# Inverse roots of the heads' mean squares: twelve VectorE operations against one GpSimd power operation

## The edit

The guess and the three Newton rounds are gone from VectorE. GpSimd raises the 40 mean squares of a partition (2 token tiles times 20 heads) to the power -0.5 in one operation. The mean squares and the inverse roots get two buffers each. `squares` of batch b+2 now stands at k = 9 of slot b (that of batch 1 at k = 3 of slot 0), and GpSimd's `head_rms(b + 2)` at the end of its work for slot b, behind scatters, gathers and layer-norm roots; `rotate` stays at k = 5 of the slot before its batch's and waits for it.

```diff
-PREP = steps(SQUARES=1, SUMS=1, MS=1, RMS_GUESS=3, RMS_INV=NEWTON, RG=1, ...
+PREP = steps(SQUARES=1, SUMS=1, MS=1, RG=1, ...
...
-        mhalf = sb("mhalf", [P, T])
+        mhalf = sb("mhalf", [P, T * QKH])
...
-        ms = sb("ms", [P, T * QKH])
-        rinv = sb("rinv", [P, T * QKH])
+        ms = [sb(f"ms{i}", [P, T * QKH]) for i in range(2)]
+        rinv = [sb(f"rinv{i}", [P, T * QKH]) for i in range(2)]
...
         def _(pool):
...
+            def head_rms(b):
+                pool.wait_ge(prep_step, at(b, PREP_STEPS, PREP["MS"]))
+                nc.gpsimd.tensor_tensor(rinv[pair(b)][:], ms[pair(b)][:], mhalf[:], ALU.pow).then_inc(rms_inv, 1)
...
             layer_rstd(0)
+            head_rms(0)
             for n in ROWS[0]:
                 layer_rstd(n)
+            head_rms(1)
...
                 for n in ROWS[b + 1]:
                     layer_rstd(n)
+                if b + 2 < NB:
+                    head_rms(b + 2)
...
         def _(dve):
...
-            def rsqrt(b, y, v, t0, t1, base):
...
-            def head_rms(b):
-                dve.wait_ge(prep_step, at(b, PREP_STEPS, PREP["MS"]))
-                rsqrt(b, rinv[:], ms[:], rt0[:], rt1[:], PREP["MS"])
...
             def rotate(b):
-                dve.wait_ge(prep_step, at(b, PREP_STEPS, PREP["RMS_INV"]))
-                dve.tensor_tensor(rg[:], rinv[:], qmul[:].rearrange("p t h -> p (t h)"), ALU.mult).then_inc(prep_step, 1)
+                dve.wait_ge(rms_inv, at(b, 1, 1))
+                dve.tensor_tensor(rg[:], rinv[pair(b)][:], qmul[:].rearrange("p t h -> p (t h)"), ALU.mult).then_inc(prep_step, 1)
...
             def prepare(b, k):
-                if k == (3 if b == 1 else 1):
-                    squares(b)
-                if k == (4 if b == 1 else 2):
-                    head_rms(b)
...
             def seq(b):
...
                     if b < LAST:
                         prepare(b + 1, k)
+                    if (b, k) == (0, 3):
+                        squares(1)
+                    if k == 9 and b + 2 < NB:
+                        squares(b + 2)
                     routing(b, k)
...
             squares(0)
-            head_rms(0)
             rotate(0)
```

More of the change, by code:

```diff
@@ L39 @@
 TINY_MAX = 2.0 ** -40
-RSQRT_MAGIC = 0x5F3759DF
 GAIN_LIMIT = 8.0
@@ L43 @@
 NEG = -1.0e30
-NEWTON = 3 * 3
 def steps(**counts):
@@ L54 @@
 TOPS = steps(TOP=T, LDIFF=1, INDEX=T, TOPF=1, HOT=1)
-PREP = steps(SQUARES=1, SUMS=1, MS=1, RMS_GUESS=3, RMS_INV=NEWTON, RG=1, XR=1, ROT=3, KF=1, K_HIGH=1, KP=1, QF=T,
+PREP = steps(SQUARES=1, SUMS=1, MS=1, RG=1, XR=1, ROT=3, KF=1, K_HIGH=1, KP=1, QF=T,
              Q_HIGH=1, QP=1, DEN=2, GATE0=2, GATE1=1)
@@ L229, in moe_attention_kernel @@
         iota8 = sb("iota8", [P, NE])
-        rt0 = sb("rt0", [P, T * QKH])
-        rt1 = sb("rt1", [P, T * QKH])
         stats = sb("stats", [P, T, 6])
-        mhalf = sb("mhalf", [P, T])
+        mhalf = sb("mhalf", [P, T * QKH])
         mv = sb("mv", [P, 4, T, 2])
@@ L342, in moe_attention_kernel @@
         ln_rstd = sem("ln_rstd")
+        rms_inv = sem("rms_inv")
         xn_step = sem("xn_step")
@@ L792, in layer_rstd @@
                 pool.wait_ge(stat_step, at(n, STAT_STEPS, STAT["VAR"]))
-                nc.gpsimd.tensor_tensor(rstd[:, n % 4], vare[:, n % 4], mhalf[:], ALU.pow).then_inc(ln_rstd, 1)
+                nc.gpsimd.tensor_tensor(rstd[:, n % 4], vare[:, n % 4], mhalf[:, 0:T], ALU.pow).then_inc(ln_rstd, 1)
+            def head_rms(b):
+                pool.wait_ge(prep_step, at(b, PREP_STEPS, PREP["MS"]))
+                nc.gpsimd.tensor_tensor(rinv[pair(b)][:], ms[pair(b)][:], mhalf[:], ALU.pow).then_inc(rms_inv, 1)
             def scatter(n):
@@ L1037, in squares @@
                 dve.wait_ge(prep_step, at(b, PREP_STEPS, PREP["SQUARES"]))
-                dve.tensor_reduce(ms[:], sq[:].rearrange("p t (h e) -> p (t h) e", e=HD), AX.X, ALU.add).then_inc(prep_step, 1)
+                dve.tensor_reduce(ms[pair(b)][:], sq[:].rearrange("p t (h e) -> p (t h) e", e=HD), AX.X, ALU.add).then_inc(prep_step, 1)
                 dve.wait_ge(prep_step, at(b, PREP_STEPS, PREP["SUMS"]))
-                dve.tensor_scalar(ms[:], ms[:], 1.0 / HD, RMS_EPS, ALU.mult, ALU.add).then_inc(prep_step, 1)
-            def head_rms(b):
-                dve.wait_ge(prep_step, at(b, PREP_STEPS, PREP["MS"]))
-                rsqrt(b, rinv[:], ms[:], rt0[:], rt1[:], PREP["MS"])
+                dve.tensor_scalar(ms[pair(b)][:], ms[pair(b)][:], 1.0 / HD, RMS_EPS, ALU.mult, ALU.add).then_inc(prep_step, 1)
             def gates(b):
```

## The program it belongs to

```python
xn = _layernorm(x)
q = (xn @ Wq.T)   # 16 heads of 8
k = (xn @ Wk.T)   # 4 heads of 8
def _rms_norm(x):
    eps = jnp.finfo(x.dtype).eps
    return x * jax.lax.rsqrt(jnp.mean(x * x, axis=-1, keepdims=True) + eps)
q = _apply_rotary(_rms_norm(q), cos, sin) * q_gain
k = _apply_rotary(_rms_norm(k), cos, sin)
...               # causal attention on both halves of q and k, then @ Wo.T
x = x + attention + experts(xn)
```

## The kernel as it stood

| what | value |
|---|---|
| median time | 918.1 us |
| the profiled execution | 917.5 us, span 915.7 us |
| mean granted TensorE clock | 0.948 |
| TensorE busy (matmul) | 773.9 us, 85% |
| VectorE busy | 684.2 us, 75%, 2632 instructions |
| ScalarE busy | 493.5 us, 54% |
| GpSimd busy | 284.2 us, 31%, 295 instructions |
| chain that ended last, by engine | VectorE 36%, TensorE 36%, GpSimd 11%, issue 11% |

### Its profile

How to read it: one execution, slowest core, us unless ns; L and a number is a source line. 1 busy time by engine, 2 the same in 40 slices (tenths; PEclk the granted TensorE clock), 3 DMA queues, 4 the chain that set the end, 5 groups by cost and what they waited for, 6 DMA issues and landing times.

```text
span 915.7 us, 28290 instructions
## 1 busy us (share of the span) xinstructions
PE 773.9 (85%) x10776; PEld 440.8 (48%) x10776; DVE 684.2 (75%) x2632; ACT 493.5 (54%) x767; POOL 284.2 (31%) x295
## 2 busy tenths in 40 slices
PE   2477588979999979888998888999999999999881
PEld 1134244545555545545555555555555555555440
DVE  4588877878888877877778887677677777766743
ACT  0245255545555545545665554566566666666660
POOL 0000660047000617640121120776453220000575
PEclk9689799999999999999999999899999999999995
DMA  6600217644222424423432333453554443332132
GB/s 185 198 1 2 97 66 237 192 156 148 102 102 89 141 100 150 150 86 132 137 117 102 101 118 107 145 172 114 190 163 140 146 139 129 133 129 71 54 84 62
DMA packets 112623, 111.95 MB, mean 122 GB/s; under 512 B 13265, under 2 KB 87137, under 8 KB 112225
## 3 DMA queue, kind: packets, MB, share of 16 engines
q1 hardware_dynamic: 104290, 93.27, 30.2%
q0 software_dynamic: 8192, 16.79, 6.2%
HBM read 25.85 MB, written 33.04 MB: 64 GB/s over the span
## 4 chain that ended last, share of the span: by engine, by line
DVE 36%; PE 36%; POOL 11%; issue 11%; ACT 2%; DMA 2%; SPq 1%; POOLq 0%; DVEq 0%; ACTq 0%
PE pvbank L612 9%; POOL x_slots L806 7%; PE sbank L548 6%; PE sbank L557 5%; POOL yg L821 4%; PE misc L486 3%; DVE hl L1174 2%; DVE partial L1160 2%; PE misc L525 2%; PE ybank L649 2%; DVE proj L1014 2%; DVE pvs L1133 2%; PE ybank L624 2%; DVE y_sb L1169 2%; DVE rt L926 1%
## 5 line engine op out<-in xcount | busy, mean ns | idle before, releaser
L731 ACT ACTIVATE probs<-sbank 128x1024 f32<-128x1024 f32 x384 | 391.0, 1019 | 83.8 <-PE sbank L557 82.8
L612 PE MATMUL pvbank<-probs,vw 128*32 128x128 f32 x6144 | 253.6, 284 | 2.9 <-ACT probs L731 1.2
L821 POOL DMA_INDIRECT yg<-y_slots,pos_i x128 | 122.3, 956 | 198.8 <-DMA y_slots<-y_sb 113.4
L612 PEld LDWEIGHTS pvbank<-probs,vw 128*32 128x32 f32 x6144 | 147.4, 110 | 63.8 <-issue 28.2
L741 ACT ACTIVATE hh<-hbank 128x256 f16<-128x256 f32 x156 | 59.8, 383 | 205.2 <-PE hbank L637 205.2
L548 PE MATMUL sbank<-idb,negb 64*128 64x256 bf16 (+1 forms) x768 | 154.2, 322 | 5.4 <-issue 5.4
L806 POOL DMA_INDIRECT x_slots<-xhl,pos_i x128 | 127.9, 999 | 98.1 <-DVE pos_i L999 60.7
L557 PE MATMUL sbank<-qT,kpad 32*128 32x512 f16 x768 | 152.0, 393 | 0.0
L793 POOL TENSOR_TENSOR rstd<-vare,mhalf 128x2 f32<-128x2 f32 x32 | 22.4, 702 | 326.5 <-DVE vare L914 326.2
L736 ACT ACTIVATE xgT<-ybank 128x256 f16<-128x256 f16 x156 | 59.8, 383 | 85.5 <-PE ybank L624 81.8
L1169 DVE SCALAR_TENSOR_TENSOR y_sb<-ybank,y_scale,wst 128x128 f32<-128x128 f32 x156 | 54.1, 346 | 48.9 <-PE ybank L651 47.4
(11 more groups left out here) (155 smaller groups left out, 1088.7 us busy)
## 6 DMA issues: line engine op xcount, KB each, us to landing
wst<-wpack SPq DMA_DIRECT2D x156, 320.0 KB
xg<-x_slots SPq DMA_DIRECT2D x156, 64.0 KB
y_slots<-y_sb SPq DMA_DIRECT2D x156, 64.0 KB
x_slots<-zeros_h SPq DMA_DIRECT2D x2, 3264.0 KB, 14.6
out_y<-partial SPq DMA_DIRECT2D x32, 128.0 KB
x_slots<-xhl,pos_i POOLq DMA_INDIRECT x128, 2.3
yg<-y_slots,pos_i POOLq DMA_INDIRECT x128
x_slots<-zeros_h SPq DMA_DIRECT2D x1, 1984.0 KB, 12.1
```

The source lines that it names most:

```text
L612: last = pe.matmul(strip[:, P:S] if kb else every_other(strip, odd), vw[pair(b)][:, (kb * GF + gf) * 32:(kb * GF + gf + 1) * 32], probs[u ...
L731: nc.scalar.activation(dst[:], src[:], ACT.Exp).then_inc(probs_ready, 1)
L821: pool.indirect_dma_start(yg[n % YG][:, t, k, :], None, y_slots[g], bass.IndirectOffsetOnAxis(ap=pos_i[:, k, c:c + 1], axis=0))\
```

## A guess before measuring

VectorE was taken to bound the kernel where the change acts: two thirds of at most 58 us over eighteen slots, 39 us, plus 4 us from the last fourteen; 918 less 43 is 875 us, between 858 and 897.

## On the chip

New time over old: 1.0093, so slower.

The kernel became slower: 928.64 us (927.73 to 929.01, five runs) against 920.18 us for the kernel before in the same comparison, a ratio of 1.0093 with a 95% interval of 1.0072 to 1.0115. The profiled execution took 927.99 us, its span is 926.2 us against 915.7, and the mean granted TensorE clock 0.928 against 0.948.

A forecast was written before the change was run, and what follows sets the result against it.

The forecast's parts named there:

- I take one to three microseconds for forty columns: GpSimd's power operation on forty columns: one to three microseconds, started most of a slot before it is needed.
- GpSimd has room: GpSimd in a slot of some 26 us: four batches of scatters take about 20 us, leaving room for the power operation.
- VectorE bounds the front of a slot, and the rounds and squares lie on its chain: Slots with layer-norm work: waits run on VectorE some ten microseconds; guess and rounds hold 2.3 us, with squares about 3.2 us.
- TensorE takes over before all is won: TensorE, over 90% busy from 200 us on, becomes the bound; only two thirds of at most 58 us, 39 us, is won.
- Two thirds of 58 us: Eighteen slots with layer-norm work: about 3.2 us leave the path in each, at most 58 us; 39 us counted as gain.
- 4 us of the late slots: Last fourteen slots: little VectorE work is left and TensorE sets the pace; 0.3 us gained each, 4 us.
- The way to a slower kernel: Forty-column power costs about 14 us, layer-norm roots come late, nine scatter slots lose some 7 us each: about 938 us; slower 0.07.

## Review

### Why the prediction was wrong

The forecast was 875 us, a gain of 43 us; the kernel lost about 8 us (928.64 against 920.18). The main cause is the length of the power operation and what stands behind it: it takes 6.8 us on 40 columns, and nine of its 32 calls stand where they hold up scatters, gathers or the start of the program, which TensorE or VectorE then waits for. With all 32 cut to two columns the kernel took 886.5 us, with those nine alone cut 887.25 us, and with only the other 23 cut 927.49 us: the nine cost 41 us. In the forecast's sum this term stood at nothing.

**The step that failed: "I take one to three microseconds for forty columns", and with it "GpSimd has room".** The trace of the kernel before had only the two-column form, 0.70 us. From 2 to 40 columns the time grows by 6.1 us, 0.16 us a column. The room was counted wrongly as well: the forecast set about 20 us of scatters against a slot of some 26 us (a slot is the stretch of one batch's attention), and in the changed kernel four batches of scatters, a layer-norm root and the power took 28.2 us (337.96 to 366.19, most of it in slot 10), where scatters and root alone had taken 21.5; the next slot lasts 24.0 us. The deadline of the power operation itself is easily met past the start: after the change VectorE waited for an inverse root only three times, 13.9 us in all, 12.5 of them at the start. GpSimd, however, works in order, and the tight deadline belongs to the next instructions: the last scatters of a group of batches, which the first expert tile of that group waits for, a gather that VectorE waits for in slot 20, and the first of the final gathers, which run one after another to the end. Between the changed kernel and the one with all power operations cut to two columns, the start takes 9.5 us more, slots 2 and 3 3.4, slot 12 10.6, slots 20 and 21 13.0 and slot 30 5.3, which is 41.7 us; the spans differ by 41.4 (926.2 against 884.8).

The Trainium skill, "GPSIMD Engine Reference", section 4.1, puts GpSimd at about twice VectorE's time for additions, products and maxima of two inputs; no run here shows that ratio. It does not price a power either: in this kernel GpSimd's subtraction of 2048 columns took 4.10 us, 2 ns a column, the power 160 ns a column.

**VectorE bounds the front of a slot, and the rounds and squares lie on its chain: right.** With the rounds left out and a constant in their place the kernel took 896.33 us, 21 us less than before; with only the squares moved it took 902.64 us, 14.7 us less.

**TensorE takes over before all is won: right, but sooner than counted.** Two thirds of 58 us (3.2 us in each of eighteen slots), and 4 us of the late slots, were expected; the kernel with all power operations cut to two columns won 31 us. In slot 7, which normalises two later batches, 1.3 us were won of the 3.2 forecast, in slot 13, which normalises one, 2.5 us. In the changed kernel every link of the chain of waits from 427.2 to 438.6 us, the front of slot 13, is TensorE's; before, VectorE held some ten microseconds of that front.

```profile
427.22 0.63 PE misc L522 x4
427.84 0.57 PE pvbank L609 x16
...
438.54 0.07 PE hbank L634
```

Slots 22 to 27 gave 0.3 to 0.7 us each, against 0.3 forecast, the two behind them nothing.

**The way to a slower kernel came nearest, with too small a chance and mostly another victim.** It let the power grow with its columns, to 14 us, so that scatters and power overfill a slot, and put 938 us on it. The power did grow, to about half of that, 6.8 us, and GpSimd was without a pause of more than 1.1 us from 329 to 409 us. The victim was to be the next batches' layer-norm roots; these made VectorE wait 6.1 us in all, 4.1 of them in slot 3. Elsewhere the scatters and gathers themselves were held up.

### What to carry to other kernels

An engine with idle time is not a free place for work: ask what stands behind the new instruction in that engine's order and who waits for it, at the slots where the engine issues transfers, at the start and at the end, since a mean over all slots shows none of these. Price an operation by a row of its own kind at its own size; one row at a twentieth of the size cannot tell the fixed part from the part for each column. And before moving work to another engine, try what moving it within its own engine gives: the squares' move alone, with the rounds left on VectorE, made this kernel 1.75% faster. Whether the power operation would pay if it stood behind a group's scatters, and not between them, was not tried.

### What the runs showed of the hardware that was not expected

On GpSimd an element-wise power costs about 0.16 us a column of 128 partitions, the mean between 2 columns (0.70 us) and 40 (6.76 us), some 80 times the 2 ns a column of a subtraction there. The twelve VectorE operations that it replaced held 2.3 us of the chain of waits.

A wait of 2.4 us on TensorE cost more than itself: with the rounds on VectorE behind the squares, sixteen value matmuls took 0.65 us just ahead of it and 1.08 us just behind it, at a granted clock of 1.00 (2.4 GHz) from 785.0 to 785.7 us and of 0.50 (1.2 GHz) from 789.2 to 790.3 us. In that run the granted clock from 700 to 800 us was 0.93 of full speed, a mean of the levels 2.4 and 1.2 GHz, and 1.00 over the same stretch of the run with all power operations cut to two columns.
